# Two pieces of the last weight move from GpSimd to VectorE, and the last product waits for the weight in two steps

## The edit

GpSimd keeps piece 1 of B. Pieces 2 and 3 are lowered by VectorE, after it has computed the correction of the norm and before it takes the router's scores, and ScalarE no longer scales them in place. TensorE waits for pieces 0 and 1 ahead of the first half of the last product, and for pieces 2 and 3 ahead of the second half.

```diff
-BY_POOL = len(SPLITS) - 3
+POOLED = FIRST["B"] + 1
...
-                for n, q in enumerate(range(BY_POOL, len(SPLITS))):
-                    pool.wait_ge(w_scaled, n + 1)
-                    nc.gpsimd.tensor_tensor(parts(q, 1), staged(q), parts(q, 0), ALU.subtract).then_inc(pool_lo, 1)
+                pool.wait_ge(w_scaled, 1)
+                nc.gpsimd.tensor_tensor(parts(POOLED, 1), staged(POOLED), parts(POOLED, 0), ALU.subtract).then_inc(pool_lo, 1)
...
                 for q in range(FIRST["B"], len(SPLITS)):
                     high(q)
-                    if q >= BY_POOL:
+                    if q == POOLED:
 
                         nc.scalar.activation(staged(q), staged(q), ACT.Copy, scale=WSC).then_inc(w_scaled, 1)
...
                 link(nc.vector.tensor_tensor(lack, lack, s, ALU.mult))
-                for q in range(FIRST["B"] + 1, BY_POOL):
+                for q in range(POOLED + 1, len(SPLITS)):
                     low(q)
                 dve.wait_ge(sc_done, 1)
...
                 z_pass(1, 1, 0).then_inc(z_done, 1)
-                lo_wait(pe, BY_POOL - 1)
-                pe.wait_ge(pool_lo, len(SPLITS) - BY_POOL)
+                lo_wait(pe, POOLED - 1)
+                pe.wait_ge(pool_lo, 1)
                 y_half(0, 0)
                 turn_z(1)
                 y_half(1, 0)
+
+                pe.wait_ge(w_lo, len(SPLITS) - 1)
                 for n in range(2):
                     y_half(n, 1).then_inc(y_done, 1)
```

## What the kernel has to compute

```python
x = x + _L0_xattn_ref(_layernorm(x), ctx_4096, ...)          # quantized product with the context
x = x + _L0_ffn_ref(_layernorm(x), ...)                      # base product + 2 of 8 experts
x = x + _L1_xattn_ref(_layernorm(x), ctx_4096, mask, ...)    # 32 heads, 8 key/value heads
x = x + _L1_ffn_ref(_layernorm(x), A_w, B_w, Wq_w, keys)     # 16 of 64 experts, rank 8

def _L1_ffn_ref(x, A_w, B_w, Wq_w, keys):
    q = jnp.einsum('bsd,rd->bsr', x, Wq_w)                   # 16 columns
    scores = jnp.einsum('bsr,er->bse', q, keys)              # 64 experts
    top_vals, top_idx = jax.lax.top_k(scores, TOP_K)
    top_w = jax.nn.softmax(top_vals, axis=-1)
    gate = jnp.sum(jax.nn.one_hot(top_idx, NUM_EXPERTS) * top_w[..., None], axis=-2)
    z = jnp.einsum('bsd,nd->bsn', x, A_w)                    # 512 columns
    z_gated = (z.reshape(..., NUM_EXPERTS, RANK) * gate[..., None]).reshape(..., BOTTLENECK)
    return jnp.einsum('bsn,on->bso', z_gated, B_w) * SCALING # 1024 columns
```

## The kernel as it stood

| | before |
|---|---|
| median of 3 runs | 465.06 us |
| lowest and highest run | 438.26 and 486.94 us |
| span of the profiled execution | 436.3 us |
| spans of its eight cores | 432.9 to 436.3 us |
| PE busy | 417.1 us (96%) |
| DVE (VectorE) busy | 356.3 us (82%) |
| ACT (ScalarE) busy | 272.9 us (63%) |
| POOL (GpSimd) busy | 7.8 us (2%), 13 instructions |

### Its profile

How to read it: one execution, slowest core, us unless ns; L and a number is a source line. 1 busy time by engine, 2 the same in 40 slices (tenths; PEclk the granted TensorE clock), 3 DMA queues, 4 the chain that set the end, 5 groups by cost and what they waited for, 6 DMA issues and landing times.

```text
span 436.3 us, 6071 instructions; the slowest of 8 cores (432.9 to 436.3 us)
## 1 busy us (share of the span) xinstructions
PE 417.1 (96%) x2163; PEld 216.9 (50%) x2164; DVE 356.3 (82%) x771; ACT 272.9 (63%) x533; POOL 7.8 (2%) x13
## 2 busy tenths in 40 slices
PE   4996999999999999999999999999999999999886
PEld 1442444454455445555554555554555555557363
DVE  2668799952599979799986989999998999888962
ACT  3428783402356644666637859888988888797610
POOL 1000000000000000000000000000000000000410
PEclk8899999999999999999999999999999999999969
DMA  7998587642187755487760342436453433345501
GB/s 162 329 284 284 178 259 202 137 144 55 47 189 194 186 159 142 112 189 177 189 159 2 98 96 80 113 98 153 127 154 98 124 118 96 109 127 153 145 2 48
DMA packets 18206, 62.36 MB, mean 143 GB/s; under 512 B 2304, under 2 KB 2432, under 8 KB 18176
## 3 DMA queue, kind: packets, MB, share of 16 engines
q1 hardware_dynamic: 18176, 61.98, 53.2%
HBM read 61.45 MB, written 0.52 MB: 142 GB/s over the span
## 4 chain that ended last, share of the span: by engine, by line
PE 80%; DVE 9%; DMA 7%; issue 1%; ACT 1%; SPq 0%; DVEq 0%; ACTq 0%
PE psum L1023 40%; PE psum L982 14%; PE psum L1100 9%; PE psum L1129 7%; PE psum L1115 6%; DMA v_mem<-in_ctx_t 5%; PE psum L1034 2%; DMA stage<-in_wblk 2%; PE psum L1142 1%; DVE w_mem L627 1%; DVE h L927 1%; DVE c_mem L900 1%; DVE c_mem L632 1%; DVE w_mem L834 1%; PE psum L1054 1%
## 5 line engine op out<-in xcount | busy, mean ns | idle before, releaser
L1023 PE MATMUL psum<-w_mem,c_mem 128*128 128x512 f16 x768 | 172.6, 383 | 9.1 <-DVE w_mem L807 4.9
L1023 PEld LDWEIGHTS psum<-w_mem,c_mem 128*128 128x128 f16 x768 | 75.2, 98 | 99.7 <-issue 7.5
L627 DVE SCALAR_TENSOR_TENSOR w_mem<-stage,w_mem 128x1024 f16<-128x1024 f32 x86 | 102.6, 1218 | 3.1 <-ACT w_mem L450 2.5
L450 ACT ACTIVATE w_mem<-stage 128x1024 f16<-128x1024 f32 x86 | 88.7, 1068 | 8.7 <-DMA stage<-in_wblk 8.7
L497 ACT ACTIVATE junk<-psum 128x128 bf16<-128x128 f32 x96 | 25.3, 281 | 50.1 <-PE psum L1023 50.1
L591 ACT ACTIVATE c_mem<-psum 128x512 f16<-128x512 f32 x64 | 34.7, 596 | 21.4 <-PE psum L1115 21.3
L1100 PE MATMUL psum<-k_mem,q_mem 128*128 128x512 f16 x192 | 46.7, 379 | 0.4 <-DVE stat L834 0.3
L834 DVE CUSTOM_DVE_ANT_0 w_mem<-psum,maskt 128x1024 f32<-128x1024 f32 x32 | 39.0, 1219 | 8.0 <-PE psum L1100 4.5
L982 PE MATMUL psum<-w_mem,h_mem 128*128 128x512 f16 x192 | 43.9, 379 | 1.5 <-DVE h_mem L852 0.7
L1023 PE MATMUL psum<-w_mem,ht 128*128 128x512 f16 x192 | 42.9, 379 | 0.0
L900 DVE TENSOR_TENSOR c_mem<-psum,c_mem 128x512 f16<-128x512 f32 x64 | 41.0, 682 | 1.0 <-ACT c_mem L591 0.9
(11 more groups left out here) (156 smaller groups left out, 390.6 us busy)
## 6 DMA issues: line engine op xcount, KB each, us to landing
stage<-in_wblk SPq DMA_DIRECT2D x94, 512.0 KB, 5.1
k_mem<-in_ctx_kn SPq DMA_DIRECT2D x8, 512.0 KB, 5.8
v_mem<-in_ctx_t SPq DMA_DIRECT2D x6, 512.0 KB, 11.9
v_mem<-in_ctx_t SPq DMA_DIRECT2D x4, 256.0 KB, 7.7
stage<-in_wblk SPq DMA_DIRECT2D x4, 256.0 KB, 8.1
stage<-in_wra SPq DMA_DIRECT2D x1, 544.0 KB, 6.8
xa<-in_x SPq DMA_DIRECT2D x1, 512.0 KB, 10.5
q_mem<-in_bias SPq DMA_DIRECT2D x1, 512.0 KB, 5.9
```

The costliest lines, as they stand in the source:

```text
L450: nc.scalar.activation(parts(q, 0), staged(q), ACT.Copy, scale=WSC).then_inc(w_hi, 1)
L627: nc.vector.scalar_tensor_tensor(parts(q, 1), staged(q), WSC, parts(q, 0), ALU.mult, ALU.subtract)\
L1023: ins = nc.tensor.matmul(bank[u % UNIT_BANKS], left, w[r][:, k, :], start=(k == 0 and (l, r) == PASSES[0]), stop=(k == KC - 1 and (l, r) = ...
```

## Expected

The prediction took the tail to be bound by one chain over several engines, from VectorE's writes of h to the last product. It summed 438.3 - 3.4 (h) + 0.2 (handing over) = 435.1 us, range 432 to 466.

## On the chip

Change in run time: -0.76%.

| | before | after |
|---|---|---|
| lowest run | 438.26 us | 434.73 us |
| profiled execution, slowest core's span | 436.3 us | 434.4 us |
| time of the profiled execution of after | - | 436.22 us |
| ratio to before, 95% interval | 1 | 0.9924 [0.9899, 0.9949] |

The kernel became 0.76% faster, about 3.3 us of 438.5, the middle of the four runs of before from 438.26 to 439.77. The medians over all 7 runs (439.77 us before, 460.77 us after) include executions, of either kernel, in which some cores ran at a lower granted clock and the time was over 20 us longer; the ratio leaves those out.

The account below looks back on a forecast made before the run.

Parts of the forecast that it names:

- GpSimd holds up the writes of h: Last layer norm at the tail: VectorE's writes of h, 1995 to 2340 ns, held up by GpSimd on a shared SBUF way.
- Minus 3.4 us for h: VectorE's two writes of h at the tail: 0.83 us in place of 4.26, all of it on the chain.
- GpSimd's one piece is done before h is written: Tail: GpSimd's remaining first piece, 2.1 us of the three, done by about 411.8, before the writes of h.
- VectorE's two new lowerings fit into 2.88 us of idle time ahead of the gate and cost 0.2 us: Ahead of VectorE's gate: 2.36 us of lowerings fit its idle wait for router scores, 0.5 us spare; handing over costs 0.2.
- TensorE's clock is worth at most 0.5 us, as faster scores only meet VectorE still lowering; the sum counts nothing for it: Router behind h: a shorter wait may keep TensorE's clock up from 0.55 and 0.50; at most 0.5 us.
- The sum: Whole kernel: 438.3 - 3.4 for h + 0.2 for handing over the lowerings = 435.1 us.
- The way to the other side: Tail: GpSimd isn't what slows h, nothing is won, lowerings push the gate back by 2.36 us, giving 440.7 us.

## Review

### Why the prediction was right, and where its steps were not

The kernel became 0.76% faster, and the main cause is that GpSimd's second and third subtraction no longer run while VectorE writes h, the normalized row tile, in two halves. With just these two subtractions put back into the new kernel, writing to an unused tile, it took 0.9996 [0.9981, 1.001] of the time before, where the changed kernel takes 0.9924 [0.9899, 0.9949]. The forecast, 435.1 us, meets 0.9924 of 438.5 us, which is 435.2. The cause was forecast rightly; that the sum is right to 0.1 us is luck, as three of its terms were off and cancelled.

- *GpSimd holds up the writes of h.* Right. Before, the second write ended 0.28 to 0.30 us behind the end of GpSimd's last piece on all eight cores, and the two writes took 3.43 to 4.42 us; after the change they took 1.00 us on six cores. The Trainium skill, SBUF — State Buffer, section "SBUF: two separate sides", describes a port pair shared by VectorE and GpSimd as "an exclusive lock, not a bandwidth split", held for a whole instruction; the trace agrees, with the constant 0.28 to 0.30 us.
- *Minus 3.4 us for h.* Somewhat too much. Two halves of an 814 ns write were put at 0.83 us, but the pair measures 1.00; and the median pair of before is 3.7 us, not the 4.26 of the slowest core, from which the term was read. That makes about 2.7 us.
- *GpSimd's one piece is done before h is written.* So it was on six of eight cores of the new kernel. On the other two it began 1.41 and 1.03 us ahead of h, where the six had 2.15 to 3.43, and h took 1.46 and 1.84 us; ScalarE had waited 2.78 and 3.16 us there for this piece to land.
- *VectorE's two new lowerings fit into 2.88 us of idle time ahead of the gate and cost 0.2 us.* This step failed. Leaving them out of the new kernel brought the gate from 6.36 to 5.41 us after the start of h, so they cost 0.95 us. The idle time was read from a core whose TensorE ran at half clock; with the clock up it is 1.36 us. More than half of the slack was made by the very delay that the change took away.
- *TensorE's clock is worth at most 0.5 us, as faster scores only meet VectorE still lowering; the sum counts nothing for it.* The reason was right, and counting nothing was wrong. With more dummy products to keep TensorE busy while h was late, and GpSimd untouched, the kernel before took 0.9968 [0.9955, 0.9982] of its time, that is 1.4 us less (0.8 to 2.0). In the new kernel the lowerings then stand on the path and take 0.95 of that back, which by these two figures leaves about 0.45 us. Before, the granted clock fell to 0.50, the 1.2 GHz level, on five of eight cores behind TensorE's wait for h (1.93 us ahead of the first half, 1.41 us ahead of the second on core 2); those five had their gate 9.09 to 11.10 us after h, the other three 7.77 to 8.01. After the change it fell on no core. The length of the two waits alone doesn't say where it falls: one core fell with 1.21 and 1.60 us, another stayed up with 1.34 and 1.61. The Trainium skill, TensorE: Matmul & The Clock Gate, Part 1, says that the throttled clock is the default and that activity releases it; the traces agree so far as more activity alone kept it at 1.00 on all eight cores.
- *The sum.* Minus 2.7 for h, minus 1.4 for the clock, plus 0.95 for the lowerings is minus 3.15 us, and 3.3 were measured; the first and the last of these are read from traces, the clock's from the ratio of its run. The forecast had minus 3.4 and plus 0.2, which is minus 3.2: 0.7 us too much for h, 0.75 too little for the lowerings, and 1.4 for the clock that it didn't count. Averaged over the eight cores, the gate came 2.6 us sooner after the start of h (6.5 us in place of 9.1); the measured time is that of the slowest core, and before the change the three slowest cores were among those whose clock fell.
- *The way to the other side*, that GpSimd isn't what slows h and the lowerings push the gate back, is refuted in its first half: with GpSimd's two subtractions put back the time of before returned. The second half came true in part, with 0.95 us of the 2.36 it priced.

ScalarE's two scalings and the split wait of the last product bring nothing by themselves: both stayed as changed when the two subtractions were put back, and the gain was gone. In the new kernel the lowerings end at 420.89 us and the last product starts at 425.69, so its wait for them is over long before. What the scalings would cost beside the short h was not run. On the slowest core of the new kernel ScalarE wrote the last two high parts until 414.39 and began its part of the turned h at 415.74; two scalings of 1.04 us more would end at 416.47, so an estimate from these rows is up to 0.7 us on a core where GpSimd's one piece comes late.

### What to carry to other kernels

Before an engine's idle time is spent on moved work, ask what makes it idle: where the cause is the delay that the change removes, the idle time goes with it. Before work is called free on GpSimd, look at what VectorE does meanwhile; a VectorE instruction that takes two to four times its usual duration with GpSimd running beside it, as the writes of h did here, may be a wait in disguise. On a chain that hands over between engines, count what a wait does to TensorE's clock behind it, and read every core, since the clock fell on only five of eight.

### What the runs showed of the hardware that was not expected

A held VectorE instruction shows its wait as duration and not as idle time: a write of 128x512 that takes 534 ns in the new kernel stood as 2340 ns in the old one. It also goes the other way. In the kernel before with more dummy products on TensorE, core 4 shows this timeline:

```profile
409.26 4.23 POOL L440 TENSOR_TENSOR k_mem<-stage,k_mem 128x1024 f16<-128x1024 f32 x2 [407.23 <-ACT stage L608]
...
411.78 2.45 DVE L927 TENSOR_SCALAR h<-xa,st 128x512 f32<-128x512 f32 x2
...
413.96 2.25 POOL L440 TENSOR_TENSOR k_mem<-stage,k_mem 128x1024 f16<-128x1024 f32 x1 [0.47 <-ACT stage L608]
```

Here VectorE got both writes in behind GpSimd's second piece, ending at 414.23, and it was GpSimd's third piece that started 0.47 us late and took 2.25 us in place of 2.13. So the pair of writes took 2.45 us on this core and 3.64 to 4.57 on six others of the same execution; on the eighth it took 2.83, its first write done in 547 ns. What decides whether GpSimd or VectorE goes next was not tried.
